# The first core's tokens placed 96 columns later, and the feed-forward on the needed columns only

## The chip, the cores and the metric

The kernel runs on all 8 NeuronCores of one Trainium2 chip. Every core executes the same program on its own data, and no core talks to another. The time is device microseconds of the slowest core. A core has a matrix engine (TensorE, PE in the profile), three engines for elementwise work (VectorE or DVE, ScalarE or ACT, GpSimd or POOL) and a queue that issues DMAs (SyncE, SP). Each engine works through its own list in order, and they wait for each other by semaphores.

## The reference

There are 4 sequences of 1024 tokens with 128 features. What is computed, cut to its core:

```python
xn = layernorm(x)
s = attn(xn)                      # 16 heads of 8, causal in blocks of 32 tokens
y = xn
for l in range(2):                # 8 heads of 64, windows of 64 tokens
    h = shift_token(y)            # half of the features come from the token before
    q, k, v = split(h @ wqkv[l])
    q, k = l2norm(q) * qs[l], l2norm(k) * ks[l]
    q, k = rotary_xpos(q, k)
    y = y + local_attention(q, k, v) @ wo[l]      # own window and the one before
    h = layernorm(shift_token(y)) * g[l] + b[l]
    a, gate = split(h @ w1[l] + b1[l])            # 341 hidden features
    y = y + (a * gelu(gate)) @ w2[l] + b2[l]
return x + s * silu(y)
```

A layer of the second branch looks back by one window and two shifted tokens. So a core that does the second half of a sequence has to compute 132 tokens ahead of its own as well.

## The kernel before

Two cores share a sequence. Each takes 640 tokens, five tiles of 128 (TILES, TOKENS): the first core tokens 0 to 639, the second 384 to 1023. Features lie on partitions and tokens along the free dimension. With 5 tiles in 2 layers there are 10 tile steps i = 0 to 9 (STREAM) of local attention, and each has q_project, k_project, v_project (three matmul records each, on split fp32r operands), q_turn and k_turn (transposes), scores, p_turn, values, o_turn and output on PE, and on DVE q_sum and k_sum (sums of squares), q_multiply and k_multiply (rotary tables), maxima, subtract, normalise and x_add. ACT squares, takes logarithms and exponentials and copies out of PSUM; POOL adds and scales q and k.

Normalising and the feed-forward run over chunks of columns (CHUNKS): 256, 256 and 128 in each layer. The input's steps are n_centre, n_square, n_variance, n_logarithm, n_inverse, n_scale, n_shift; then input_high and input_low split the result for the projections. A feed-forward chunk f (0 to 2 in layer 0, 3 to 5 in layer 1) has f_centre, f_variance, f_ups (three parts, two matmuls each), f_down (three matmuls) on PE, f_square, f_logarithm, f_inverse, f_gate on ACT, f_scale, f_hidden, f_add on DVE. All of these matmuls but the projections are fp32, and each leaves two records in the trace. The other branch has the names that begin with a_. At the end gate_product, gate_tanh and gate join the branches, chunk by chunk, and SP stores each chunk.

The order of each engine's work is written out as a list of steps (PE_STEPS, ACT_STEPS, DVE_STEPS, POOL_STEPS), and so is the PSUM bank of each result (B_Q, B_APROJ and so on). A matmul that takes a bank waits until the bank's last readers are through. SP loads in this order: const, the first chunk of x, two thirds of layer 0's wqkv, vecs, the rotary tables, the other chunks of x, the last third, then the rest. The warm steps are matmuls on a constant whose results nobody reads.

Of the kernel before, what the change touches and what calls it, by code (L numbers as in the profile page):

```python
# [98 lines left out]
B_Y = (4, 0, 5, 7, 6, 0, 1, 5, 6, 0)

B_FSTAT = (0, 2, 3, 1, 6, 0)
B_FUP = (0, 5, 0, 2, 3, 4, 1, 2, 6, 5, 3, 0, 5, 7, 0, 1, 5, 7)
B_FY = (6, 5, 5, 3, 0, 1)
B_FBIAS = (4, 5)
# [4 lines left out]
    warm:12 warm:13 warm:14 warm:15 q_project:0 n_centre:1 q_project:1 n_centre:2 k_project:0 k_project:1
    a_project:0 n_variance:1 n_variance:2 a_project:1 a_project:2 a_project:3 a_project:4 a_project:5 a_project:6  # L110
    a_project:7 v_project:0 v_project:1 a_project:8 q_project:2 q_project:3 k_project:2 k_project:3 a_project:9
    q_turn:0 q_turn:1 f_bias:0 f_bias:1 q_project:4 k_turn:0 a_project:10 a_project:11 k_project:4 v_project:2
    v_project:3 k_turn:1 scores:0 k_turn:2 scores:1 q_turn:2 q_turn:3 p_turn:0 p_turn:1 scores:2 values:0 k_turn:3
    p_turn:2 p_turn:3 o_turn:0 scores:3 output:0 values:1 p_turn:4 p_turn:5 q_turn:4 o_turn:1 values:2 k_turn:4
    output:1 a_scores:0 p_turn:6 p_turn:7 o_turn:2 scores:4 f_centre:0 v_project:4 f_variance:0 values:3 output:2
    f_ups:0 f_ups:1 o_turn:3 f_ups:2 a_scores:1 output:3 f_down:0 a_turn:0 a_turn:1 p_turn:8 p_turn:9 f_centre:1
    a_scores:2 k_project:5 k_project:6 q_project:5 f_variance:1 values:4 a_values:0 a_values:1 q_project:6 f_ups:3
    f_ups:4 f_ups:5 a_values:2 a_output:0 o_turn:4 k_turn:5 q_turn:5 output:4 f_down:1 a_turn:2 f_centre:2
    scores:5 a_output:1 v_project:5 f_variance:2 q_project:7 k_project:7 q_project:8 k_turn:6 q_turn:6 a_values:3
    f_ups:6 f_ups:7 f_ups:8 scores:6 k_project:8 p_turn:10 p_turn:11 f_down:2 v_project:6 values:5 v_project:7  # L120
    q_project:9 a_out_turn:0 p_turn:12 p_turn:13 o_turn:5 k_project:9 q_turn:7 values:6 k_turn:7 v_project:8
    output:5 a_output:2 o_turn:6 scores:7 output:6 a_out_turn:1 v_project:9 q_turn:8 f_centre:3 a_values:4
    f_variance:3 k_turn:8 p_turn:14 k_turn:9 p_turn:15 q_turn:9 scores:8 scores:9 f_ups:9 f_ups:10 f_ups:11
    values:7 p_turn:16 p_turn:17 f_down:3 o_turn:7 values:8 p_turn:18 p_turn:19 output:7 o_turn:8 values:9
    a_scores:3 output:8 o_turn:9 a_out_turn:2 a_out_project:0 f_centre:4 output:9 a_scores:4 f_variance:4
    f_centre:5 a_out_project:1 a_turn:3 f_variance:5 a_out_project:2 a_turn:4 f_ups:12 a_output:3 a_output:4
    f_ups:13 f_ups:14 f_ups:15 f_ups:16 f_ups:17 f_down:4 a_out_turn:3 a_out_turn:4 f_down:5 a_out_project:3
    a_out_project:4
"""
ACT_STEPS = """  # L130
    n_square:0 wqkv_high:0 n_logarithm:0 n_inverse:0 n_shift:0 wqkv_high:1 q_square:0 q_square:1 wqkv_high:2
    k_square:0 n_square:1 n_square:2 norm_floor:0 n_logarithm:1 n_logarithm:2 n_inverse:1 n_inverse:2 k_square:1
# [13 lines left out]
    f_gate:10 f_gate:11 exps:16 exps:17 o_copy:7 exps:18 exps:19 o_copy:8 o_copy:9 f_square:4 a_out_turned:2
    a_kept:0 f_logarithm:4 f_square:5 a_kept:1 f_inverse:4 a_exps:3 f_logarithm:5 f_inverse:5 a_kept:2 a_exps:4
    gate_tanh:0 f_gate:12 f_gate:13 f_gate:14 f_gate:15 f_gate:16 f_gate:17 a_out_turned:3 a_out_turned:4 a_kept:3
    a_kept:4 gate_tanh:1 gate_tanh:2
"""  # L150
DVE_STEPS = """
    constants:0 zeros:0 wqkv_low:0 n_scale:0 input_high:0 input_low:0 wqkv_low:1 q_sum:0 q_multiply:0 q_sum:1
    k_sum:0 k_multiply:0 wqkv_low:2 a_multiply:0 n_scale:1 n_scale:2 a_multiply:1 a_multiply:2 a_multiply:3
# [1 line left out]
    q_multiply:2 q_sum:2 a_multiply:8 input_high:2 a_multiply:9 input_low:2 k_sum:2 q_multiply:3 k_multiply:2
    f_bias_add:0 f_bias_add:1 a_multiply:10 a_multiply:11 q_sum:3 k_sum:3 k_multiply:3 q_multiply:4 maxima:0
    maxima:1 subtract:0 subtract:1 maxima:2 maxima:3 subtract:2 subtract:3 k_sum:4 normalise:0 q_sum:4
    k_multiply:4 maxima:4 maxima:5 subtract:4 subtract:5 normalise:1 maxima:6 maxima:7 subtract:6 subtract:7
    x_add:0 normalise:2 x_add:1 wqkv_low:3 a_maxima:0 wqkv_low:4 a_subtract:0 maxima:8 maxima:9 subtract:8
    subtract:9 f_scale:0 x_add:2 normalise:3 f_hidden:0 f_hidden:1 f_hidden:2 a_maxima:1 a_subtract:1 wqkv_low:5  # L160
    x_add:3 f_add:0 input_high:3 input_low:3 a_maxima:2 a_subtract:2 k_multiply:5 q_sum:5 q_multiply:5 k_sum:5
    f_scale:1 a_spread:0 normalise:4 q_multiply:6 k_sum:6 a_spread:1 f_hidden:3 f_hidden:4 f_hidden:5 q_sum:6
    a_normalise:0 a_spread:2 x_add:4 k_multiply:6 f_add:1 input_high:4 input_low:4 maxima:10 maxima:11 subtract:10
# [1085 lines left out]
```

## Time and profile before

| | us |
|---|---|
| median of 3 runs | 154.06 (153.99 to 154.13) |
| the profiled execution | 154.22 |
| its span, slowest core (5) | 152.4 |
| spans of the 8 cores | 149.3 to 152.4 |
| busy in the span: PE, DVE, ACT, POOL | 140.4, 122.4, 92.8, 62.5 |

The span runs from a core's first to its last instruction; some 1.8 us of the execution lie around it. A matmul's end is modelled, so busy PE is not PE at its peak. The granted clock is TensorE's: 1.00 is 2.4 GHz, 0.50 is 1.2 GHz.

### The profile page before, as it was taken

How to read it: one execution, taken by the hardware profiler on the slowest of the kernel's cores; microseconds unless marked ns; L12 is line 12 of the kernel's file. 1: busy time of each engine (PE TensorE's matmuls, PEld its weight loads, DVE VectorE, ACT ScalarE, POOL GpSimd, SP SyncE). 2: the span in 40 equal slices, each digit the busy share in tenths (PEclk: the TensorE clock that was granted, in tenths of full speed). 3: DMA queues.
4: the chain of work that ended last, by engine and by line, in shares of the span. 5: the costliest groups of instructions: out<-in, count | busy, mean ns of one | idle time of the engine just before them, and what ended most of it. 6: DMA issues, size and time to landing. Idle time of an engine off the chain costs nothing.

```text
span 152.4 us, 4815 instructions; the slowest of 8 cores (149.3 to 152.4 us)
## 1 busy us (share of the span) xinstructions
PE 140.4 (92%) x1809; PEld 116.4 (76%) x1809; DVE 122.4 (80%) x256; ACT 92.8 (61%) x201; POOL 62.5 (41%) x67
## 2 busy tenths in 40 slices
PE   0799799989999999999999989999999999999980
PEld 0798578867888887877788876888988888887860
DVE  3238999988689899767999999999986797466684
ACT  3263868744589344685756855968636964437940
POOL 0059589958693941020466080604787000000000
PEclk9999999955999999999999999999999999999997
DMA  5999965100103100002000003004131000000011
GB/s 70 242 292 322 302 216 127 38 2 15 24 0 74 37 4 0 4 16 54 6 4 0 0 4 76 0 0 113 31 68 43 4 0 4 0 0 4 6 34 52
DMA packets 5734, 8.74 MB, mean 57 GB/s; under 512 B 656, under 2 KB 2832, under 8 KB 5712
## 3 DMA queue, kind: packets, MB, share of 16 engines
q1 hardware_dynamic: 5712, 8.44, 20.6%
q8 instruction: 15, 0.25, 0.7%
q14 instruction: 7, 0.06, 0.1%
HBM read 5.58 MB, written 0.33 MB: 39 GB/s over the span
## 4 chain that ended last, share of the span: by engine, by line
PE 71%; DVE 4%; issue 2%; ACT 1%; DVEq 0%
PE ps L443 54%; PE ps L452 17%; DVE lsplit L966 1%; DVE R L1067 1%; DVE smax L1010 0%; DVE ksin L1002 0%; DVE prob L1019 0%; DVE A_OUT L1081 0%; DVE kcos L1004 0%; ACT A_OUT L762 0%; DVE R L1041 0%; DVE x_in L1083 0%; ACT tanh L859 0%; DVE A_OUT L1076 0%; DVEq L331 0%
## 5 line engine op out<-in xcount | busy, mean ns | idle before, releaser
L443 PE MATMUL ps<-wqkv,lsplit 128*128 128x512 f32 x90 | 27.9, 441 | 0.7 <-DVE lsplit L971 0.5
L443 PEld LDWEIGHTS ps<-wqkv,lsplit 128*128 128x128 f32 x90 | 16.9, 203 | 5.1 <-issue 1.4
L1157 POOL TENSOR_TENSOR kr<-kcos,ksin 128x512 f32<-128x512 f32 x10 | 13.2, 1317 | 14.8 <-DVE kcos L1004 13.2
L1150 POOL TENSOR_TENSOR qr<-qr,rnorm 128x512 f32<-128x512 f32 x10 | 10.6, 1062 | 10.0 <-ACT rnorm L791 9.9
L443 PE MATMUL ps<-fx,w 128*128 128x256 f32 (+3 forms) x72 | 14.7, 350 | 0.0
L1010 DVE TENSOR_REDUCE smax<-ps 128x4 f32<-128x512 f32 x20 | 12.8, 683 | 2.3 <-PE ps L443 2.2
L822 ACT ACTIVATE pT<-ps 128x512 f32<-128x512 f32 x20 | 11.0, 600 | 5.5 <-PE ps L452 5.5
L1145 POOL TENSOR_TENSOR qr<-qcos,qsin 128x512 f32<-128x512 f32 x10 | 12.8, 1278 | 3.5 <-DVE qcos L983 2.9
L698 ACT ACT_TABLE_LOAD x10 | 12.8, 1283 | 0.9 <-PEq L1241 0.7
L1019 DVE TENSOR_TENSOR prob<-ps,smax 128x512 f32<-128x512 f32 x20 | 12.8, 680 | 0.0
L443 PEld LDWEIGHTS ps<-fx,w 128*128 128x128 f32 (+1 forms) x72 | 10.9, 178 | 2.3 <-issue 0.6
L1136 POOL TENSOR_TENSOR kexp<-kR,const 128x512 f32<-128x512 f32 x5 | 5.4, 1091 | 16.1 <-PE ps L443 16.1
L443 PEld LDWEIGHTS ps<-VB,pT 128*64 128x64 f32 x160 | 10.1, 137 | 2.4 <-issue 2.2
L443 PE MATMUL ps<-V,pT 128*64 128x65 f32 x160 | 11.5, 224 | 0.0
L443 PE MATMUL ps<-VB,pT 128*64 128x65 f32 x160 | 11.5, 224 | 0.0
L443 PE MATMUL ps<-oT,wo 128*128 128x128 f32 x80 | 11.2, 282 | 0.0
L827 ACT ACTIVATE oT<-ps 128x512 f32<-128x512 f32 x10 | 6.0, 597 | 8.4 <-PE ps L452 8.4
L1162 POOL TENSOR_TENSOR kr<-kr,rnorm 128x512 f32<-128x512 f32 x10 | 10.5, 1050 | 1.3 <-ACT rnorm L791 1.1
L452 PE MATMUL ps<-const,prob 128*128 128x128 f32 x80 | 10.9, 276 | 0.0
L443 PEld LDWEIGHTS ps<-oT,wo 128*128 128x128 f32 x80 | 9.8, 191 | 1.2 <-issue 0.7
L443 PE MATMUL ps<-kT,qT 64*64 64x128 f32 x320 | 10.5, 269 | 0.0
L443 PEld LDWEIGHTS ps<-V,pT 128*64 128x64 f32 x160 | 10.1, 137 | 0.0
(117 smaller groups left out, 334.5 us busy)
## 6 DMA issues: line engine op xcount, KB each, us to landing
VB<-V SPq DMA_DIRECT2D x19, 130.0 KB, 2.4
wqkv_in<-in_wqkv SPq DMA_DIRECT2D x6, 256.0 KB, 7.0
w_in<-in_w SPq DMA_DIRECT2D x1, 682.0 KB, 9.9
ltab<-in_ltab SPq DMA_DIRECT2D x2, 320.0 KB, 6.7
arot<-in_arot SPq DMA_DIRECT2D x1, 640.0 KB, 9.3
wo<-in_wo SPq DMA_DIRECT2D x1, 512.0 KB, 13.3
awt<-in_awt SPq DMA_DIRECT2D x1, 384.0 KB, 8.4
w<-in_w SPq DMA_DIRECT2D x1, 384.0 KB, 13.8
```

Of the source, the lines that this page charges most:

```text
L443: return nc.tensor.matmul(out_, l, r, start=start, stop=stop, skip_group_check=True)
L452: return nc.tensor.matmul(out_, in_, ident, is_transpose=True, start=True, stop=True, skip_group_check=True)
L698: act.add_instruction(mybir.InstLoadActFuncSet(name=nc.get_next_instruction_name(), engine=mybir.EngineType.Activation, act_func_set_id=wh ...
L822: nc.scalar.activation(pT[:, grp, :], ps[:, B_PT[n], :], ACT.Exp).then_inc(l_exp[grp], 1)
L827: nc.scalar.activation(oT[:], ps[:, B_OT[i], :], ACT.Copy).then_inc(l_oT, 1)
L1010: v.tensor_reduce(smax[:, i % 2, PAIRS * grp:PAIRS * (grp + 1)], ps[:, B_S[2 * i + grp], :].rearrange("p (s k) -> p s k", s=PAIRS), AX_X, ...
L1019: v.tensor_tensor(prob[:, i % 2, grp, :].rearrange("p (s k) -> p s k", s=PAIRS), ps[:, B_S[2 * i + grp], :].rearrange("p (s k) -> p s k", ...
L1136: g.tensor_tensor(kexp[:, t % 2, :].rearrange("p (b h k) -> p b h k", b=BLKS, h=INGRP), tile(kR, t).rearrange("p (b k) -> p b k", b=BLKS). ...
L1145: g.tensor_tensor(qr[:, i % 2, :], qcos[:], qsin[:], ALU.add).then_inc(l_qadd, 1)
L1150: g.tensor_tensor(hd(qr[:, i % 2, :]), hd(qr[:, i % 2, :]), rnorm[:, i % 2, 0:HEADS].unsqueeze(2).broadcast_to([P, HEADS, HD]), ALU.mult). ...
L1157: g.tensor_tensor(kr[:, i % 2, :], kcos[:], ksin[:], ALU.add).then_inc(l_kadd, 1)
L1162: g.tensor_tensor(hd(kr[:, i % 2, :]), hd(kr[:, i % 2, :]), rnorm[:, i % 2, HEADS:2 * HEADS].unsqueeze(2).broadcast_to([P, HEADS, HD]), AL ...
```

## The change

The second core of a sequence keeps its tokens. The first core's 640 columns now hold 96 columns of zeros (LEAD) and tokens 0 to 543, so tokens start at column 96. With that, nobody needs the first 64 columns behind layer 0's feed-forward, or the first 96 behind layer 1's: FCHUNKS gives chunks of 192, 256 and 128 columns in layer 0 and 160, 256 and 128 in layer 1. Input is normalised in chunks of 128, 256 and 256 (ICHUNKS). Local attention still runs over all tiles, with three mask kinds in place of two, and the mask transfer is larger. Two small DVE operations (keep_or_clear) clear the column ahead of the first token on the first core. All four orders and all banks are written anew.

```diff
+LEAD = 96
-CHUNKS = [(t, min(CW, TOKENS - t)) for t in range(0, TOKENS, CW)]
+ICHUNKS = [(0, P), (P, CW), (P + CW, CW)]
+WHOLE = [(t, min(CW, TOKENS - t)) for t in range(0, TOKENS, CW)]
+FCHUNKS = [[(max(t, first), t + w - max(t, first)) for t, w in WHOLE] for first in (WIN, LEAD)]
...
-B_APROJ = (0, 4, 7, 6, 1, 3, 7, 6, 2, 5, 3, 2)
+B_APROJ = (1, 2, 4, 0, 3, 2, 4, 6, 7, 2, 0, 1)
...
-    n_centre:0 warm:0 warm:1 warm:2 n_variance:0 warm:3 warm:4 warm:5 warm:6 warm:7 warm:8 warm:9 warm:10 warm:11
+    n_centre:0 n_variance:0 warm:0 warm:1 warm:2 warm:3 warm:4 warm:5 warm:6 warm:7 warm:8 warm:9 warm:10 warm:11
...
+        def input_chunk(t):
+            return (t + 1) // TPC
+        def split_chunk(n):
+            return (WHOLE if n // NCH else ICHUNKS)[n % NCH]
...
-                pe.wait_ge(n_x, t // TPC + 1)
+                pe.wait_ge(n_x, input_chunk(t) + 1)
...
-                pe.wait_ge(l_split, NCH * L + m // TPC + 1)
+                pe.wait_ge(l_split, NCH * L + (m // TPC if L else input_chunk(m)) + 1)
...
-                    kind = 1 if w else min(m, 1)
+                    kind = 0 if m == 0 else 1 if m == 1 and w == 0 else 2
...
-                start, w = CHUNKS[c]
+                start, w = FCHUNKS[L][c]
...
-                for kind in range(2):
+                for kind in range(3):
...
+            def keep_or_clear(last, r, count):
+                last.then_inc(lead_in, 1)
+                dve.wait_ge(lead_in, count)
+                return v.tensor_scalar(r[64:P, LEAD:LEAD + 1], r[64:P, LEAD:LEAD + 1], keep[64:P], None, ALU.mult)
...
+                if L > 0 and m == 0:
+                    last = keep_or_clear(last, R[2 * L + 1], L + 1)
...
+                if L + 1 < DEPTH and c == 0:
+                    last = keep_or_clear(last, R[2 * L + 2], L + 1)
...
-        start = (core % 2) * LATER
+        start = LATER if core % 2 else -LEAD
...
-    own = (slice(0, SPLIT_AT), slice(HALO, TOKENS))
+    own = (slice(LEAD, LEAD + SPLIT_AT), slice(HALO, TOKENS))
```

PE's order at the start. mean_w with mean_w is a warm step, x_in with centre_w is n_centre, sq with mean_w n_variance, wqkv with lsplit a projection, X with awt an a_project, awt with X an a_values. Before:

```order
L443 MATMUL ps<-x_in,centre_w 128x256
L443 MATMUL ps<-mean_w 128x128 x3
L443 MATMUL ps<-sq,mean_w 128x256
L443 MATMUL ps<-mean_w 128x128 x13
L443 MATMUL ps<-wqkv,lsplit 128x512 x3
L443 MATMUL ps<-x_in,centre_w 128x256
L443 MATMUL ps<-wqkv,lsplit 128x512 x3
L443 MATMUL ps<-x_in,centre_w 128x128
L443 MATMUL ps<-wqkv,lsplit 128x512 x6
L443 MATMUL ps<-X,awt 128x256
```

Now:

```order
L455 MATMUL ps<-x_in,centre_w 128x128
L455 MATMUL ps<-sq,mean_w 128x128
L455 MATMUL ps<-mean_w 128x128 x12
L455 MATMUL ps<-wqkv,lsplit 128x512 x6
L455 MATMUL ps<-mean_w 128x128
L455 MATMUL ps<-x_in,centre_w 128x256 x2
L455 MATMUL ps<-sq,mean_w 128x256 x2
L455 MATMUL ps<-awt,X 32x128 x16
L455 MATMUL ps<-X,awt 128x128 x4
L455 MATMUL ps<-X,awt 128x256 x2
L455 MATMUL ps<-wqkv,lsplit 128x512 x15
```

No warm step stands ahead of the first n_variance any more, only one tile's projections come ahead of the second and third n_centre, and an a_values has moved to the start.

DVE's order ahead of the first maxima (smax) on the same stretch. sq to nt is q_sum or k_sum, qsin and qcos are q_multiply, ksin and kcos k_multiply, rot an a_multiply, smax maxima, prob subtract. Before:

```order
L908 TENSOR_TENSOR rot<-ps,arot 128x128 x2
L988 TENSOR_REDUCE nt<-sq 128x8
L993 TENSOR_REDUCE nt<-sq 128x8
L1002 TENSOR_TENSOR ksin<-ps,lrot 128x512
L1004 TENSOR_TENSOR kcos<-ps,lrot 128x512
L981 TENSOR_TENSOR qsin<-ps,lrot 128x512
L983 TENSOR_TENSOR qcos<-ps,lrot 128x512
L1010 TENSOR_REDUCE smax<-ps 128x4 x2
L1019 TENSOR_TENSOR prob<-ps,smax 128x512 x2
```

Now:

```order
L1000 TENSOR_REDUCE nt<-sq 128x8
L920 TENSOR_TENSOR rot<-ps,arot 128x256 x3
L1014 TENSOR_TENSOR ksin<-ps,lrot 128x512
L1016 TENSOR_TENSOR kcos<-ps,lrot 128x512
L1022 TENSOR_REDUCE smax<-ps 128x4 x2
L1031 TENSOR_TENSOR prob<-ps,smax 128x512 x2
L993 TENSOR_TENSOR qsin<-ps,lrot 128x512
L995 TENSOR_TENSOR qcos<-ps,lrot 128x512
```

The multiplication of q for tile 4 has moved from ahead of the first maxima to behind the first subtract.

PE's order at the end. hid with w is f_down, const with oA a_out_turn, oAT with awt a_out_project. Before:

```order
L443 MATMUL ps<-hid,w 128x256 x3
L452 MATMUL ps<-const,oA 128x128 x2
L443 MATMUL ps<-hid,w 128x128 x3
L443 MATMUL ps<-oAT,awt 128x128 x2
L192 UNCONDITIONAL_BRANCH
```

Now:

```order
L455 MATMUL ps<-hid,w 128x256 x3
L455 MATMUL ps<-oAT,awt 128x128
L464 MATMUL ps<-const,oA 128x128
L455 MATMUL ps<-hid,w 128x128 x3
L464 MATMUL ps<-const,oA 128x128
L455 MATMUL ps<-oAT,awt 128x128
L455 MATMUL ps<-mean_w 128x128
L455 MATMUL ps<-oAT,awt 128x128
L196 UNCONDITIONAL_BRANCH
```

The last transposition now stands behind the last f_down, and a warm step ahead of the last a_out_project.

## Rows read from the trace of the kernel before

**Rows 1.** The page, span and part 1: busy us (share) and count of records.

```profile
span 152.4 us, 4815 instructions; the slowest of 8 cores (149.3 to 152.4 us)
...
PE 140.4 (92%) x1809; PEld 116.4 (76%) x1809; DVE 122.4 (80%) x256; ACT 92.8 (61%) x201; POOL 62.5 (41%) x67
```

**Rows 2.** Stretches of core 5: length, busy us by engine (records), granted clock, DMA share, GB/s.

```profile
28.00:32.00 4.00, 2.94 (x22) 2.43 (x22) 4.00 (x8) 3.33 (x10) 3.25 (x4) 0.85 0.01 2
32.00:36.00 4.00, 4.00 (x15) 3.42 (x14) 3.57 (x12) 1.90 (x5) 3.16 (x3) 0.50 0.00 0
...
40.00:146.00 106.00, 105.01 (x1606) 87.24 (x1599) 89.31 (x182) 68.81 (x142) 37.32 (x35) 1.00 0.09 20
```

**Rows 3.** Order of time, PE: start us, us, instruction; core 5, then core 0.

```profile
37.94 0.41 PE L443 MATMUL ps<-lmask,ident_bf 64*64 64x512 bf16 x4
...
34.85 0.41 PE L443 MATMUL ps<-lmask,ident_bf 64*64 64x512 bf16 x4
```

**Rows 4.** The cores: span and mean granted clock.

```profile
core 0: 149.3 us, clock 0.986
...
core 5: 152.4 us, clock 0.971
```

**Rows 5.** Order of time, DVE: core 5, core 0, and core 5's first maxima.

```profile
13.72 0.69 DVE L988 TENSOR_REDUCE nt<-sq 128x8 f32<-128x512 f32 x1 [0.59 <-ACT sq L768]
...
12.36 0.69 DVE L988 TENSOR_REDUCE nt<-sq 128x8 f32<-128x512 f32 x1 [0.58 <-ACT sq L768]
...
39.29 1.29 DVE L1010 TENSOR_REDUCE smax<-ps 128x4 f32<-128x512 f32 x2 [1.78 <-PE ps L443]
```

**Rows 6.** Groups by form, PE, core 5: count, busy us, mean ns, idle before.

```profile
L443 PE MATMUL ps<-fx,w 128*128 128x256 f32 x32 | 8.1, 389 | 0.0
...
L443 PE MATMUL ps<-fx,w 128*128 128x128 f32 x16 | 2.2, 281 | 0.0
...
L443 PE MATMUL ps<-hid,w 128*128 128x256 f32 x16 | 4.2, 384 | 0.0
...
L443 PE MATMUL ps<-hid,w 128*128 128x128 f32 x8 | 1.3, 284 | 0.0
...
L443 PE MATMUL ps<-awt,X 128*32 128x128 f32 x160 | 5.2, 275 | 0.0
```

**Rows 7.** Order of time, PE, core 5: projections at either clock.

```profile
23.18 3.04 PE L443 MATMUL ps<-wqkv,lsplit 128*128 128x512 f32 x12
...
33.20 4.19 PE L443 MATMUL ps<-wqkv,lsplit 128*128 128x512 f32 x9
```

**Rows 8.** Order of time, core 5, the start; in brackets idle before and its releaser.

```profile
4.68 1.19 PE L443 MATMUL ps<-x_in,centre_w 128*128 128x256 f32 x2 [4.68 <-DMA x_in<-in_xT]
...
5.91 0.39 ACT L706 ACTIVATE sq<-ps 128x256 f32<-128x256 f32 x1 [3.88 <-PE ps L443]
...
6.84 0.69 DVE L913 TENSOR_TENSOR wqkv<-wqkv_in,wqkv 128x512 fp32r<-128x512 f32 x1 [2.92 <-ACT wqkv L747]
...
6.94 1.06 PE L443 MATMUL ps<-sq,mean_w 128*128 128x256 f32 x2
...
12.12 0.93 PE L443 MATMUL ps<-wqkv,lsplit 128*128 128x512 f32 x3
```

**Rows 9.** The page, part 2: GB/s moved in 40 slices of 3.81 us.

```profile
GB/s 70 242 292 322 302 216 127 38 2 15 24 0 74 37 4 0 4 16 54 6 4 0 0 4 76 0 0 113 31 68 43 4 0 4 0 0 4 6 34 52
```

**Rows 10.** Groups by form, DVE and ACT, core 5.

```profile
L899 DVE TENSOR_TENSOR X<-sq,ps 128x256 f32<-128x256 f32 x2 | 0.8, 415 | 1.5 <-ACT sq L717 1.5
...
L899 DVE TENSOR_TENSOR X<-sq,ps 128x128 f32<-128x128 f32 x1 | 0.3, 279 | 0.0
...
L892 DVE MEMSET R<- 64x1 f32 x2 | 0.1, 59 | 0.1
...
L698 ACT ACT_TABLE_LOAD x10 | 12.8, 1283 | 0.9 <-PEq L1241 0.7
```

**Rows 11.** Order of time, PE, core 5, the end.

```profile
147.42 0.61 PE L443 MATMUL ps<-oAT,awt 128*128 128x128 f32 x4
```

More of the change, by code:

```diff
@@ L99 @@
[L99 to L104, printed above, removed]
-PE_STEPS = """
-    n_centre:0 warm:0 warm:1 warm:2 n_variance:0 warm:3 warm:4 warm:5 warm:6 warm:7 warm:8 warm:9 warm:10 warm:11
[L109 to L128, printed above, removed]
@@ L146 @@
[L146 to L149, printed above, removed]
+    n_square:0 n_logarithm:0 n_inverse:0 wqkv_high:0 n_shift:0 wqkv_high:1 q_square:0 k_square:0 n_square:1
+    n_square:2 wqkv_high:2 n_logarithm:1 n_inverse:1 n_logarithm:2 norm_floor:0 n_inverse:2 n_shift:1 n_shift:2
@@ L155 @@
[L155 to L163, printed above, removed]
-    subtract:11 f_scale:2 q_sum:7 q_multiply:7 k_multiply:7 a_normalise:1 k_sum:7 f_hidden:6 f_hidden:7 f_hidden:8
@@ L165 @@
-    maxima:12 maxima:13 subtract:12 subtract:13 f_add:2 input_high:5 input_low:5 a_spread:3 q_sum:8 normalise:5
-    q_multiply:8 k_sum:8 k_multiply:8 k_sum:9 q_sum:9 normalise:6 k_multiply:9 x_add:5 q_multiply:9 x_add:6
-    maxima:14 maxima:15 subtract:14 subtract:15 a_normalise:2 f_scale:3 a_spread:4 maxima:16 maxima:17 maxima:18
-    maxima:19 subtract:16 subtract:17 f_hidden:9 f_hidden:10 f_hidden:11 normalise:7 subtract:18 subtract:19
-    f_add:3 normalise:8 x_add:7 normalise:9 a_maxima:3 x_add:8 a_subtract:3 x_add:9 a_maxima:4 a_subtract:4
@@ L170 @@
-    f_scale:4 f_scale:5 gate_product:0 a_normalise:3 a_normalise:4 f_hidden:12 f_hidden:13 f_hidden:14 f_hidden:15
-    gate:0 f_hidden:16 f_hidden:17 f_add:4 f_add:5 gate_product:1 gate_product:2 gate:1 gate:2
+    constants:0 zeros:0 n_scale:0 input_high:0 input_low:0 wqkv_low:0 wqkv_low:1 q_sum:0 q_multiply:0 k_sum:0
+    k_multiply:0 wqkv_low:2 n_scale:1 n_scale:2 a_multiply:0 a_multiply:1 input_high:1 input_low:1 a_spread:0
+    a_multiply:2 a_multiply:3 a_multiply:4 a_multiply:5 input_high:2 input_low:2 q_sum:1 q_multiply:1 k_sum:1
@@ new lines @@
+    a_maxima:2 f_scale:0 x_add:2 f_hidden:0 f_hidden:1 f_hidden:2 wqkv_low:4 wqkv_low:5 x_add:3 a_subtract:2
+    f_add:0 input_high:3 input_low:3 maxima:8 maxima:9 subtract:8 subtract:9 k_multiply:5 k_sum:5 q_sum:5
+    q_multiply:5 normalise:4 q_sum:6 f_scale:1 a_spread:1 q_multiply:6 k_multiply:6 x_add:4 k_sum:6 f_hidden:3
+    f_hidden:4 f_hidden:5 a_normalise:0 a_spread:2 a_normalise:1 a_spread:3 f_add:1 input_high:4 input_low:4
+    maxima:10 maxima:11 subtract:10 subtract:11 f_scale:2 k_sum:7 k_multiply:7 q_multiply:7 q_sum:7 f_hidden:6
@@ new lines @@
+    f_hidden:7 f_hidden:8 maxima:12 maxima:13 q_multiply:8 subtract:12 q_sum:8 subtract:13 f_add:2 input_high:5
+    input_low:5 k_sum:8 normalise:5 k_multiply:8 q_sum:9 a_normalise:2 q_multiply:9 normalise:6 x_add:5 k_sum:9
+    k_multiply:9 x_add:6 maxima:14 maxima:15 subtract:14 subtract:15 maxima:16 f_scale:3 maxima:17 subtract:16
+    subtract:17 a_spread:4 f_hidden:9 normalise:7 f_hidden:10 f_hidden:11 maxima:18 maxima:19 subtract:18
+    subtract:19 f_add:3 normalise:8 x_add:7 normalise:9 a_maxima:3 a_subtract:3 x_add:8 a_maxima:4 a_subtract:4
```

221 lines of the change are left out of this document (126 added, 95 removed).

## The prediction

> **What bounds the kernel now.** I read the page's busy shares first, then the stretches of equal length, then the spans of the cores, and last the order of time at the start. The page says that TensorE (PE) is busy for 140.4 us of a span of 152.4 us, 92%, with VectorE (DVE) next at 80% [rows 1]. A share is only an average, so the second look is at stretches: from 40 to 146 us PE is busy 105.01 of 106.00 us at a granted clock of 1.00, while DVE has 89.31 [rows 2]. In that stretch whatever PE no longer does should come off the end. Before it, things differ: from 28 to 32 us PE is busy only 2.94 of 4.00 us and DVE 4.00, and from 32 to 36 us the granted clock is 0.50, which is the 1.2 GHz level [rows 2]. There PE waits for DVE, its clock falls, and then PE is the late one.
>
> The reading on which I build most is a landmark: S, the start of scores:0, the first matmul that reads lmask. It stands at 37.94 us on core 5 and at 34.85 us on core 0 [rows 3]; their spans are 152.4 and 149.3 us [rows 4]. From S to the end that is 114.46 us on the one and 114.45 us on the other. So past S all cores run the same PE-paced program, and the 3.1 us between the cores come wholly from ahead of S. The forecast falls into two sums: where S goes, and what happens to the 114.45 us behind it.
>
> Ahead of S I measure from q_sum:0, the first reduction of squares on DVE, which starts at 13.72 us on core 5 and 12.36 us on core 0 [rows 5]. From it to S it is 24.22 us on core 5 and 22.49 us on core 0. On core 5 DVE works on from 13.72 until it waits 1.78 us, to 39.29 us, for the scores [rows 5], so its own work there takes 37.51 - 13.72 = 23.8 us.
>
> **The change part by part.**
>
> *Narrower feed-forward.* A 256-column fx matmul record takes 8.1/32 = 0.253 us and a 128-column one 2.2/16 = 0.138 us [rows 6]: 0.116 us for 128 columns, 0.90 ns a column. Each fp32 matmul leaves two records (72 fx records for 36 f_ups matmuls). A feed-forward chunk has 11 such matmuls (f_centre, f_variance, six f_ups, three f_down), 22 records, so 19.9 ns a column. The first chunk goes from 256 to 192 columns in layer 0 and to 160 in layer 1, 160 columns in all: 3.2 us of PE work, all of it behind S. If only the 12 fx records of a chunk shortened so, it would be 1.7 us; at the whole rate of the wide record (0.253/256) it would be 3.5 us. I take 3.2, because the hid records of f_down fall much alike, from 4.2/16 = 0.263 us to 1.3/8 = 0.163 us [rows 6], and the statistics are the same kind of fp32 matmul.
>
> The Trainium skill (TensorE: Matmul & The Clock Gate, section Back-to-back issue gap) speaks against this part: it says that in a stream of weight loads and matmuls the spacing is set by both, and gives 81 ns at 128 columns and 131 ns at 512. By that slope, 0.13 ns a column, the 160 columns would give back an estimated 0.5 us in place of 3.2 us. The rows above have nearly seven times that slope for these fp32 forms, so the measurement decides here.
>
> *Work moved across S.* PE now does q_project:4, v_project:2 and v_project:3 behind S, and a_values:0 ahead of it. A projection is three records; twelve take 3.04 us [rows 7], so 0.76 us each, 2.28 us for three. a_values is 32 of the 160 records that take 5.2 us [rows 6], 1.04 us. Net 1.24 us of PE work goes from ahead of S to behind it: it makes S earlier where PE sets S, and D, the time from S to the end, longer by 1.24 us.
>
> *The start.* On core 5, PE gets x at 4.68 us and starts q_project:0 at 12.12 us [rows 8]. The first chunk is now 128 columns. (a) 64 KB less at the 242 GB/s of the page's second slice [rows 9] is 0.26 us; between 0 and 0.5, I take 0.2. (b) The chain's ACT and DVE steps get half as wide: n_scale goes from 415 to 279 ns with the width [rows 10], 0.14 us; there are eight such steps (square, logarithm, exponential, scale, two shift copies, two splits): 1.1 us. (c) Two PE steps, 1.19 and 1.06 us for two records each [rows 8], lose by the fx slope 0.23 us each and at most half of themselves; I take 0.6 for both. (d) n_variance:0 no longer stands behind three warm matmuls: the square ended at 5.91 + 0.39 = 6.30 us, the matmul began at 6.94 [rows 8]; 0.6 us. Against that, (e) wqkv_low:0, 0.69 us at 6.84 us under a DVE wait before [rows 8], now follows input_low:0, and q_project:0 needs it: +0.65 us; (f) wqkv_high:0 now precedes n_shift:0 on ACT, partly under n_scale: between 0 and 0.65, I take 0.3. Sum: 0.2 + 1.1 + 0.6 + 0.6 - 0.65 - 0.3 = 1.55, say 1.6 us earlier (0.9 to 2.4). So q_sum:0 starts near 12.1 us on a core like core 5.
>
> *From q_sum:0 to S.* DVE's work up to maxima:0 loses q_multiply:4 and gains a_spread:0. Two 128x512 instructions take 1.29 us [rows 5], so that is -1.29 + 0.645 = -0.65: 23.15 us. S comes 39.29 - 37.94 = 1.35 us ahead of maxima:0, so DVE alone allows S 21.8 us after q_sum:0. PE alone: 24.22 - 1.24 = 23.0 us on a core like core 5, 21.25 us on one like core 0. The lower clock is what separates these two: nine projection records take 4.19 us at the 1.2 GHz level where twelve take 3.04 us at 2.4 GHz [rows 7]. I see no reason that this fall goes away: f_bias and waits for DVE still stand there, only interleaved with projections. For the slowest core I take 22.6 us, towards the end of 21.8 to 23.0 that a slow core showed. S then stands at 12.1 + 22.6 = 34.7 us, 3.2 us earlier than 37.94.
>
> In this stretch PE also waits for the second input chunk: a_project:1 takes the bank of n_centre:1 and so waits for n_scale:1, and v_project:0 and q_project:1 stand behind it. The other DMAs keep their order. The third mask copy on ACT and the larger mask transfer lie ahead of masks:0, whose readers come only at S; I cost them at nothing, under DVE's 23 us, and at 0.6 us (one more 128x512 copy) if ACT is the late one.
>
> *The end and the small additions.* a_out_turn:4 now follows f_down:5, and one warm matmul stands ahead of a_out_project:4. Before, the last two pairs of projection records began at 147.42 us [rows 11], right behind f_down:5. Another transposition, its ACT copy and a warm step come between: 0 to 0.8 us, I take 0.4. Two keep_or_clear operations on DVE, after f_add:0 and x_add:5, wait for their own predecessor; input_high:3 (for k_project:5) and k_sum:9 stand queued behind. The nearest row is a 64x1 memset of 59 ns [rows 10]; I take 0.1 us each with the wait, 0.2, at most 0.6 and at least nothing. ACT gets two more table loads, 1.28 us each [rows 10], near exps:19 and f_square:4. PE has values:9 and output:9 to do meanwhile, so nothing; without that cover up to 1.3 us.
>
> **Sum.** S: -1.6 - 1.6 = -3.2. Behind S: -3.2 + 1.24 + 0.4 + 0.2 = -1.36. Together -4.6 us. The profiled execution took 154.22 us, 1.82 us more than its span and 0.16 us above the median of 154.06. 154.22 - 4.6 = 149.6; against the median 149.5 us.
>
> **The rivals.**
>
> *The start gives nothing.* Chunk 1 lands as late as before and DVE meets the same wait later; the moved PE work is then only shuffled. What is left is -3.2 + 0.6 and perhaps a lost cover: 151.5 us. For it: the long DMA queue ahead of chunk 1. Against it: q_sum:0 hangs on chunk 0 alone, and DVE is 4.00 of 4.00 us busy from 28 to 32 us [rows 2], so earlier work counts.
>
> *PE is not slowed ahead of S.* If no half-level stretch is left, S follows DVE at 21.8 us: another 0.8 us, and with the best start 1.6: 148.0 us.
>
> *The columns give little back* (weight loads set the pace): 3.2 becomes 0.5, 152.2 us. The fx rows speak against it.
>
> *Slower: the clock falls early and stays low.* Between k_project:0 and q_project:1 PE has only short matmuls and waits for DVE's n_scale:1. If its clock falls there and stays at 1.2 GHz up to S, 27 projection records cost 0.466 in place of 0.253 us each, 5.7 us, and the other fp32 matmuls a few more; with the 1.6 us of slow core 5 already counted, S comes some 6.5 us later than I say: 156 us. It turns the gain into a loss once the low stretch costs 4.6 us more than before. For it: one drop stands in the trace after just such a stretch [rows 2]. Against it: from 4.68 us on PE is fed with warm matmuls, and projections follow quickly. The Trainium skill (same page, Part 1) says that the default state is throttled and activity releases it, which agrees with the drop after 28 to 32 us.
>
> **How the numbers follow.** My forecast, 148.6 to 150.7 us: 0.50. No slow stretch, 147.6 to 148.6: 0.13. The start gives nothing, 150.7 to 152.5: 0.20. Little from the columns or a new wait behind S, 152.2 to 153.7: 0.05. Within 0.2% (153.75 to 154.37, about what a measurement of this kernel can tell from no change): 0.03. Slower: 0.09. So faster 0.88. The range 147.6 to 152.5 leaves out the last three and a little of the third.
>
> **What would show it.** Feed-forward: fx records of 192 and 160 columns between 0.138 and 0.253 us. Start: q_sum:0 near 12.1 us, S near 34.7 us on the slowest core. From S to the end near 113.1 us on every core. Wrong: S at 36 us or more, a granted clock of 0.5 in another stretch, or PE idle for more than 1.5 us between 40 us and the end.

## The result, and the profile after

The changed kernel takes 149.66 us (median of 4 runs, 149.13 to 149.80) where the kernel before takes 154.03 us beside it: ratio 0.9716, interval 0.9685 to 0.9746. The forecast was 149.5. The profiled execution took 149.69 us, 1.79 us more than the span of its slowest core, core 6.

The page of the changed kernel, the span and part 1 (as [rows 1]):

```profile
span 147.9 us, 4817 instructions; the slowest of 8 cores (143.4 to 147.9 us)
...
PE 136.2 (92%) x1805; PEld 113.9 (77%) x1805; DVE 118.4 (80%) x258; ACT 94.5 (64%) x204; POOL 62.6 (42%) x67
```

PE still has 92% of the span, with 4.2 us less work in a span 4.5 us shorter: the share alone tells nothing of what happened. The landmarks do. First the order of time of PE and of DVE, S (scores:0) and q_sum:0, in each case core 6 and then core 0 (as [rows 3, 5]):

```profile
35.75 0.41 PE L455 MATMUL ps<-lmask,ident_bf 64*64 64x512 bf16 x4
...
32.87 0.41 PE L455 MATMUL ps<-lmask,ident_bf 64*64 64x512 bf16 x4
```

```profile
12.20 0.69 DVE L1000 TENSOR_REDUCE nt<-sq 128x8 f32<-128x512 f32 x1 [1.32 <-ACT sq L780]
...
11.82 0.69 DVE L1000 TENSOR_REDUCE nt<-sq 128x8 f32<-128x512 f32 x1 [0.86 <-ACT sq L780]
```

The cores of that execution, span and mean granted clock (as [rows 4]):

```profile
core 0: 145.0 us, clock 1.000
...
core 6: 147.9 us, clock 0.971
```

Three differences, slowest core against slowest core, make up the 4.5 us of the span (D is the time from S to the end):

| us | before, core 5 | after, core 6 | gain | predicted |
|---|---|---|---|---|
| start to q_sum:0 | 13.72 | 12.20 | 1.52 | 1.6 |
| q_sum:0 to S | 24.22 | 23.55 | 0.67 | 1.6 |
| D, S to the end | 114.46 | 112.15 | 2.31 | 1.36 |

The first row is the least certain: q_sum:0 starts between 10.23 and 13.06 us on the eight cores, and on their mean the start gains 1.44 us (13.59 to 12.15). D is 112.12 to 112.22 us on all eight cores. From q_sum:0 to S it is 21.02 to 21.05 us on three cores, 21.91 to 21.93 on four and 23.55 on core 6. What separates these three classes stands in the stretches of core 6 (columns as in [rows 2]):

```profile
24.00:26.50 2.50, 2.50 (x21) 2.19 (x21) 2.50 (x7) 2.33 (x7) 1.95 (x3) 1.00 0.05 13
26.50:33.70 7.20, 7.20 (x28) 6.16 (x28) 6.35 (x15) 4.31 (x10) 5.45 (x6) 0.53 0.15 35
40.00:146.00 106.00, 102.39 (x1560) 86.37 (x1558) 89.06 (x192) 69.66 (x147) 36.58 (x34) 1.00 0.11 25
```

From 26.5 to 33.7 us the granted clock is 0.53, nearly all at the 1.2 GHz level, with PE booked busy all the time. Cores 0, 3 and 7 have 1.00 there, cores 1, 2, 4 and 5 one fall of about half that length. The order of time of PE on core 6 shows what stands ahead of the fall:

```profile
23.45 1.33 PE L455 MATMUL ps<-vecs,w_in 128*128 128x1 f32 x12
24.72 0.95 PE L455 MATMUL ps<-wqkv,lsplit 128*128 128x512 f32 x3
25.52 0.60 PE L464 MATMUL ps<-const,qr 128*128 128x128 f32 x4
26.01 1.70 PE L455 MATMUL ps<-vecs,w_in 128*128 128x1 f32 x12
27.57 1.63 PE L455 MATMUL ps<-wqkv,lsplit 128*128 128x512 f32 x3
```

These are f_bias:0 and f_bias:1, two times six fp32 matmuls that stream one column each; the projection behind the second takes 1.63 us, the one ahead 0.95. That became the first theory to test.

### The profile page after: what moved, and what is told of

Read it like the earlier page. It is cut to its first block, busy times and chain, and to the rows that moved or that the text cites. A ratio compares the mean times of both kernels' runs of the same rounds, so it can differ in the third digit from the quotient of the medians.

```text
span 147.9 us, 4817 instructions; the slowest of 8 cores (143.4 to 147.9 us)
## 1 busy us (share of the span) xinstructions
PE 136.2 (92%) x1805; PEld 113.9 (77%) x1805; DVE 118.4 (80%) x258; ACT 94.5 (64%) x204; POOL 62.6 (42%) x67
## 4 chain that ended last, share of the span: by engine, by line
PE 81%; DVE 7%; issue 4%; ACT 3%; DMA 2%; SPq 0%; ACTq 0%; DVEq 0%
PE ps L455 63%; PE ps L464 18%; DMA x_in<-in_xT 2%; DVE wqkv L925 1%; DVE prob L1031 1%; ACT L710 1%; ACT gel L865 1%; DVE smax L1022 1%; DVE R L1087 1%; DVE A_OUT L1103 0%; DVE pA L947 0%; DVE qcos L995 0%; ACT kT L826 0%; ACT sq L780 0%; DVE kcos L1016 0%
## 5 line engine op out<-in xcount | busy, mean ns | idle before, releaser
L455 PEld LDWEIGHTS ps<-wqkv,lsplit 128*128 128x128 f32 x90 | 16.4, 198 | 4.3 <-issue 0.6
L455 PE MATMUL ps<-fx,w 128*128 128x256 f32 (+7 forms) x72 | 13.1, 327 | 0.0
L455 PE MATMUL ps<-VB,pT 128*64 128x65 f32 x160 | 11.3, 223 | 0.3 <-issue 0.2
L455 PEld LDWEIGHTS ps<-fx,w 128*128 128x128 f32 (+1 forms) x72 | 10.2, 178 | 1.4 <-issue 0.5
L780 ACT ACTIVATE sq<-ps 128x512 f32<-128x512 f32 x10 | 6.0, 596 | 7.3 <-PE ps L455 5.5
```

The source lines that it names most:

```text
L455: return nc.tensor.matmul(out_, l, r, start=start, stop=stop, skip_group_check=True)
L780: nc.scalar.activation(sq[:, 0, :], ps[:, B_Q[i], :], ACT.Square).then_inc(l_qsq, 1)
```

## The experiments

Each run is of the changed kernel with one edit, unless it says otherwise; times are medians, ratios are to the kernel before in the same set of runs.

**The columns alone.** Whole feed-forward chunks in the new orders.

```diff
-FCHUNKS = [[(max(t, first), t + w - max(t, first)) for t, w in WHOLE] for first in (WIN, LEAD)]
+FCHUNKS = [[(max(t, first), t + w - max(t, first)) for t, w in WHOLE] for first in (0, 0)]
```

> The changed kernel with the feed-forward over all 640 columns again; orders, banks and input chunks as changed. My theory: 160 columns at 19.9 ns are 3.2 us of PE work behind S (the start of scores:0), so S stays where it is (32 to 36 us by core) and the time from S to the end goes from 112.15 us to about 115.4 us: a time near 152.9 us. Rival (weight loads set the pace of these matmuls): 0.5 us, near 150.2 us. Rival (the gain lies in the orders and the earlier start alone): no change, 149.7 us.

152.78 us, ratio 0.9936 (0.9916 to 0.9957). D is 114.66 to 114.79 us on all cores. The columns are therefore worth 114.72 - 112.15 = 2.57 us, not 3.2. All else that the change does behind S costs 114.72 - 114.45 = 0.27 us (0.38 from the mean of the cores before, 114.34), not 1.84. The theory of this run held, though the columns gave less than its 3.2 us.

**The columns in the kernel before.** Only the chunks of 192 and 160 columns are put into it. On the first core of each pair the feed-forward of the first 64 and 96 columns, which hold tokens there, is left out.

```diff
+FCHUNKS = [[(max(t, first), t + w - max(t, first)) for t, w in CHUNKS] for first in (64, 96)]
-start, w = CHUNKS[c]
+start, w = FCHUNKS[L][c]
```

> The kernel before with chunks of 192 and 160 columns in place of the first 256 in layers 0 and 1, tokens where they were. It leaves out the feed-forward of columns 0 to 63 in layer 0 and 0 to 95 in layer 1. My theory: S stays at 35 to 38 us, from S to the end 114.4 us becomes about 111.2 us, the time about 150.8 us. Rival (in the old order the freed PE time is lost to waits for DVE): 113 us or more from S to the end, the time over 152.5 us.

152.53 us, ratio 0.9921 (0.9880 to 0.9962). D is 113.15 to 113.51 us on the eight cores against 114.19 to 114.46: on the mean the same columns are worth 1.0 us here, and on core 5, which gains most, 1.3. The theory asked for 3.2; the rival's figures came. Stretches from S to the end, the kernel before and then this one, both core 5:

```profile
37.94:152.40 114.46, 109.10 (x1660) 90.30 (x1659) 93.87 (x193) 71.64 (x151) 38.43 (x36) 0.99 0.09 22
```

```profile
37.05:150.20 113.15, 106.73 (x1660) 89.30 (x1659) 93.56 (x195) 70.82 (x151) 39.15 (x37) 0.99 0.10 23
```

PE's work falls by 2.37 us, close to the 2.57, but its time without work grows from 5.36 to 6.42 us; in both cases 4.36 us of it lie behind PE's last record. PE's waits for DVE's prob go from 0.2 to 0.8 us; the rest of the growth lies in short stops. In the new orders the columns cost no such time: PE is without work for 114.71 - 109.08 = 5.63 us with whole columns and for 112.15 - 106.64 = 5.51 us without.

**The first input chunk.** Chunks of 256, 256 and 128 columns as before, new orders.

```diff
-ICHUNKS = [(0, P), (P, CW), (P + CW, CW)]
+ICHUNKS = [(0, CW), (CW, CW), (2 * CW, P)]
```

> The changed kernel with the input chunks of before, 256, 256 and 128, in the changed orders. My theory: q_sum:0 on DVE starts about 1.4 us later than with 128 first (near 13.5 in place of 12.1 us), S follows by about as much less what q and k of tile 1 no longer wait for, so 0.5 to 1.4 us later; from S to the end 112.15 us stays. Time 150.2 to 151.1 us. Rival (the first chunk's width does not matter, as the warm matmuls or the second chunk set the start): S within 0.3 us, 149.7 us. Rival (the second half of the first chunk arriving early helps more than it costs): S earlier, under 149.4 us.

152.13 us, ratio 0.9908 (0.9876 to 0.9939). q_sum:0 starts at 14.53 us on the mean of the cores, in the changed kernel at 12.15, before at 13.59. By these means the small chunk is worth 2.4 us, more than the 1.4 of the theory, and the other edits to the start cost 0.9. Neither is known to better than some tenths: in the other profiled runs that leave the changed kernel's start alone, the mean lies between 11.9 and 12.6 us. S follows by all of it: 36.28 against 33.94 us on the mean. D stays at 112.10 to 112.35.

**The bias steps moved.** Both f_bias steps and their additions go behind S, to where v_project:4 and normalise:1 stand.

```diff
-... f_bias:0 k_project:3 q_turn:0 f_bias:1 q_project:3 ...
+... k_project:3 q_turn:0 q_project:3 ...
-... p_turn:5 v_project:4 output:0 ...
+... p_turn:5 v_project:4 f_bias:0 f_bias:1 output:0 ...
```

> The changed kernel with both f_bias steps (24 matmul records of one column each) moved from ahead of S to behind v_project:4, with the DVE additions that read them. Theory A: the clock falls to 0.5 near 27 us because these matmuls, though booked as busy, give the array almost nothing to do; then no core shows 0.5 between 20 and 40 us, all cores lie at 21 us from q_sum:0 to S or less, S at most 34 us on the slowest core, and the time from S to the end grows by the 2.6 us of the moved work to about 114.7 us. The slowest core then ends near 148.5 us, time near 150.2 us. Theory B: the clock falls because PE waits for DVE ahead of that; then 0.5 still stands in most cores and S on the slowest core stays near 35 us, time near 151.5 us.

153.93 us, ratio 1.0011 (0.9972 to 1.0051): the whole gain of the change is gone. Order of time of PE, and stretches, core 2:

```profile
48.62 3.18 PE L455 MATMUL ps<-vecs,w_in 128*128 128x1 f32 x24 [0.32 <-DVE on L1043]
```

```profile
20.00:40.00 20.00, 16.80 (x152) 13.34 (x152) 19.52 (x36) 16.57 (x38) 18.65 (x19) 1.00 0.26 74
48.00:50.00 2.00, 1.68 (x16) 1.41 (x14) 0.49 (x2) 1.16 (x4) 1.15 (x2) 1.00 0.00 0
50.00:58.00 8.00, 7.59 (x94) 6.78 (x94) 3.10 (x9) 0.60 (x1) 0.89 (x1) 0.57 0.08 19
```

The fall moves along with the bias steps, and q_sum:0 to S is 21.04 to 21.11 us on all cores. But behind S PE sets the pace. There the steps cost their 3.18 us, which no wait for DVE takes up (D is 115.6 us on core 0, where no fall shows between 28 and 66 us, 3.45 more than in the changed kernel), and the low stretch 1.5 to 3.0 us more (D 117.05 to 118.59 on the other seven). The cause held, the forecast of the time did not. Moving could not tell one-column streams from some other trait of these steps, so the next run left them in place.

**The bias steps with more columns.** Place, number and weights of the matmuls stay; each streams 64 columns, of which one is read.

```diff
-last = mm(ps[0:n, B_FBIAS[L], c:c + 1], w1_in[:, L, u:u + n], vecs[:, L, 1:2])
+last = mm(ps[0:n, B_FBIAS[L], c * FB:(c + 1) * FB], w1_in[:, L, u:u + n], vecs[:, L, 1:1 + FB])
+FB = 64
```

> The changed kernel, where each of the 12 matmuls of the bias steps f_bias:0 and f_bias:1 streams 64 columns in place of one (the other 63 are columns of the same vector tile that nobody reads; f_bias_add reads every 64th column). Place, count and weight loads of the steps stay. Theory (the array has next to nothing to do in these one-column matmuls, though PE is booked busy, and the clock falls behind them): the 24 records last about as long as before, there is no half-level stretch between 25 and 36 us on any core, q_sum:0 to S is 21.0 to 21.3 us on all eight, the slowest core's S comes 1 to 2.5 us earlier, time 148.0 to 148.8 us. Rival (the fall comes from the weight loads, from waits around these steps, or from the work ahead of them): the half-level stretch stays on five or more cores, 149.5 to 150.0. A second rival: it goes here and another comes behind S, as when the steps were moved; then D grows over 112.3 on the cores that show it, 149 to 152.

147.95 us, ratio 0.9623 (0.9584 to 0.9662), below the changed kernel's interval. Order of time of PE and a stretch, core 6:

```profile
23.58 1.38 PE L456 MATMUL ps<-vecs,w_in 128*128 128x64 f32 x12
...
26.14 1.38 PE L456 MATMUL ps<-vecs,w_in 128*128 128x64 f32 x12
27.33 0.94 PE L456 MATMUL ps<-wqkv,lsplit 128*128 128x512 f32 x3
```

```profile
26.50:33.70 7.20, 6.89 (x48) 5.31 (x51) 7.07 (x19) 6.39 (x16) 6.67 (x7) 1.00 0.17 38
```

Twelve records take 1.38 us where one-column records took 1.33, so the wider streams cost next to nothing, and the fall is gone: 1.00 on every core, 21.02 to 21.05 us from q_sum:0 to S on all eight. Place, order and weight loads are the same, so the fall hangs on the one-column streams.

**The same in the kernel before.** Only this edit, in the old orders.

```diff
-last = mm(ps[0:n, B_FBIAS[L], c:c + 1], w1_in[:, L, u:u + n], vecs[:, L, 1:2])
+last = mm(ps[0:n, B_FBIAS[L], c * FB:(c + 1) * FB], w1_in[:, L, u:u + n], vecs[:, L, 1:1 + FB])
```

> The kernel before, where the bias matmuls stream 64 columns in place of one, and nothing else. Theory (the fall ahead of S in the kernel before too hangs on these matmuls): no half-level stretch between 26 and 42 us, q_sum:0 to S 21.0 to 21.9 in place of 22.2 to 24.2, S to end 114.3 to 114.5 as before, time 151.2 to 152.8. Rival (there the clock falls for PE's waits for DVE between 28 and 32 us): the half-level stretch stays on five or more cores and q_sum:0 to S is 22.2 to 24.2, time 153.3 to 154.3. A rival between: the fall goes but DVE sets S, q_sum:0 to S 21.9 to 22.2.

152.32 us, ratio 0.9899 (0.9863 to 0.9935), and no core shows the half level ahead of S: the theory held. So the change is worth as much with the fall taken from both kernels (ratios 0.9899 and 0.9623, a quotient of 0.972) as with it (0.9716). From q_sum:0 to S it is now 21.04 to 21.77 us, and the spread has another cause. On cores 0 and 1 the clock is 1.00 in this stretch, yet they take 21.76 and 21.77. Order of time of DVE and POOL around input_high:2, core 1 and then core 3, which takes 21.04:

```profile
27.74 1.27 POOL L1147 TENSOR_TENSOR qr<-qcos,qsin 128x512 f32<-128x512 f32 x1
...
28.17 0.93 DVE L968 CAST lsplit<-R 128x128 fp32r<-128x128 f32 x1
28.97 1.26 POOL L1159 TENSOR_TENSOR kr<-kcos,ksin 128x512 f32<-128x512 f32 x1
...
29.21 1.17 DVE L973 TENSOR_TENSOR lsplit<-R,lsplit 128x128 fp32r<-128x128 f32 x1
...
27.85 0.22 DVE L968 CAST lsplit<-R 128x128 fp32r<-128x128 f32 x1
27.91 1.28 POOL L1147 TENSOR_TENSOR qr<-qcos,qsin 128x512 f32<-128x512 f32 x1 [0.53 <-PE ps L453]
```

The same CAST takes 0.22 us when it starts ahead of a POOL TENSOR_TENSOR and 0.93 us when that is under way: it ends as POOL's ends (29.10 and 29.01). These 0.71 us are nearly all of the 0.73 us between the two cores. The Trainium skill (SBUF — State Buffer, section SBUF: two separate sides) says that GpSimd and certain VectorE operations share a pair of ports by an exclusive lock, which whoever starts first holds for its whole instruction; these rows agree. Cores 4 to 7 have the short CAST but a granted clock of 0.81, between the two levels, from about 22.5 to 38 us, and take 21.7; there D is 114.57 to 114.81, a little over the 114.3 to 114.5 of the theory. That the clock of 0.81 is what costs them the time is likely, but no run tried it.

**What sets S.** On top of the wide bias steps k_project:4 goes behind scores:0.

```diff
-... a_project:10 a_project:11 k_project:4 scores:0 q_project:4 ...
+... a_project:10 a_project:11 scores:0 k_project:4 q_project:4 ...
```

> The kernel with 64 columns in the bias matmuls (147.95 us, q_sum:0 to S 21.04 and S to end 112.15 us on all cores), where k_project:4, three records or 0.76 us by the rows, moves from ahead of scores:0 to behind it on PE. Theory of the prediction's step (PE paces both sides of S, so work moved across S is given at one side and taken at the other): q_sum:0 to S 20.2 to 20.4, S to end 112.8 to 113.0, time 147.7 to 148.2. Rival (the projection falls into waits for DVE behind S and is hidden there): q_sum:0 to S as in the theory, S to end under 112.6, time 147.2 to 147.6. Second rival (S hangs on DVE or ACT, not on PE): q_sum:0 to S over 20.8, S to end 112.1 or more, time 147.9 to 148.8.

148.90 us, ratio 0.9679 (0.9642 to 0.9715). S does not come earlier, 21.02 to 21.05 us after q_sum:0, while D grows from 112.13 to 112.23 (wide bias alone) to 112.83 to 112.99: the second rival, whose range of time ended at 148.8. The work is paid for behind S and buys nothing ahead of it, because PE now waits there. Order of time of PE, core 4:

```profile
33.46 0.41 PE L456 MATMUL ps<-lmask,ident_bf 64*64 64x512 bf16 x4 [0.62 <-DVE rot L921]
```

The last run takes that wait on: on DVE a_multiply:9, the reader of the bank that scores:0 takes, goes ahead of q_multiply:3.

```diff
-k_multiply:2 a_multiply:8 q_multiply:3 q_sum:3 a_multiply:9 a_multiply:10 ...
+k_multiply:2 a_multiply:8 a_multiply:9 q_multiply:3 q_sum:3 a_multiply:10 ...
```

> The kernel with 64 columns in the bias matmuls and k_project:4 behind scores:0 (148.9 us, q_sum:0 to S 21.03, S to end 112.87), where on DVE a_multiply:9 stands ahead of q_multiply:3 and q_sum:3 in place of behind them, three instructions or about 2 us of DVE work earlier. There PE waits 0.62 us for a DVE rot instruction before it can start scores:0. Theory (scores:0 waits for the bank that a_multiply:9 reads, so DVE's order sets S, and PE's work is late only 0.6 us before that): q_sum:0 to S 20.4 to 20.6, S to end as before this edit, time 148.2 to 148.5. Rival (another DVE instruction or ACT's turned copies hold S as long): q_sum:0 to S 20.9 to 21.1, time 148.6 to 149.1. Second rival: S comes earlier, but DVE's maxima behind it do not, and S to end grows by as much: q_sum:0 to S 20.4 to 20.6, S to end 113.3 to 113.5, time 148.7 to 149.1.

148.29 us, ratio 0.9621 (0.9584 to 0.9657). q_sum:0 to S is 20.41 to 20.44 us on all cores, 0.61 us less, the length of the wait; D is 112.86 to 113.03. The theory held, and in time the two moves together gain nothing over the wide bias steps alone (0.9621 against 0.9623):

```profile
32.84 0.41 PE L456 MATMUL ps<-lmask,ident_bf 64*64 64x512 bf16 x4
```

**A table load.** gate_tanh:0 moves on ACT from ahead of o_copy:8 to behind a_exps:4, next to the other gates, which takes away two of the twelve table loads.

```diff
-... exps:18 exps:19 gate_tanh:0 o_copy:8 ...
+... exps:18 exps:19 o_copy:8 ...
-... a_exps:4 f_gate:12 ...
+... a_exps:4 gate_tanh:0 f_gate:12 ...
```

> The changed kernel, where only gate_tanh:0 moves on ScalarE, from ahead of o_copy:8 to behind a_exps:4, next to the other gate functions: two of the twelve table loads of 1.28 us go, one of them the one at 132.5 us that stands in the chain with 0.95. Theory: half to all of that 0.95 comes back behind S, D 111.2 to 111.7, time 148.7 to 149.2. Rival: PE had other work under it or gate_tanh:0 itself comes late now for a_out_project: D 112.0 to 112.6, time 149.5 to 150.1.

149.27 us, ratio 0.9698 (0.9650 to 0.9746), not told from the changed kernel's by the time. By the landmark it is: D is 111.79 to 111.89 us on all cores, 0.33 us less than 112.15. The theory asked for 0.5 to 0.95 and the rival for nothing; two loads fewer are worth less than the one load's place in the chain, and more than the nothing that I had put down.

**Fewer warming steps.** warm:8 to warm:11 are left out.

```diff
-... warm:6 warm:7 warm:8 warm:9 warm:10 warm:11 q_project:0 ...
+... warm:6 warm:7 q_project:0 ...
```

> The changed kernel with eight warming matmuls at the start in place of twelve. On the slowest core the first projection starts at 10.59 us, when the last warming record ends, while its weights are there at about 9.97. Theory: the projection and q_sum:0 come 0.4 to 0.6 us earlier and S with them, q_sum:0 at 11.6 to 11.8 on that core, time 149.1 to 149.4. Rival: the warming matmuls keep the clock up, and with fewer of them a half-level stretch appears before 14 us: the projection is no earlier or its records last longer, time 149.7 to 151.

149.60 us, ratio 0.9701 (0.9648 to 0.9755), not told from the changed kernel. The first projection starts 0.2 us earlier on the mean of the cores (10.34 against 10.54 us), q_sum:0 does not (12.25 against 12.15). The rival shows on part of the cores. Order of time of PE, the first two projections on core 6 of the changed kernel, then on cores 0 and 4 of this one:

```profile
10.59 1.64 PE L455 MATMUL ps<-wqkv,lsplit 128*128 128x512 f32 x6
```

```profile
9.68 2.10 PE L454 MATMUL ps<-wqkv,lsplit 128*128 128x512 f32 x6
...
11.26 2.90 PE L454 MATMUL ps<-wqkv,lsplit 128*128 128x512 f32 x6 [1.25 <-DVE wqkv L924]
```

On cores 4 and 5 these six records take 2.90 us, 0.48 each, the pace of the 1.2 GHz level (0.47 by [rows 7]), and on cores 0, 1 and 3 they take 2.1 us. q_sum:0 comes latest on cores 4 and 5, at 13.55 and 13.54 us. In the changed kernel the six take 1.63 to 1.79 us on the seven cores that have them in one row. So the last four warm steps are not for nothing: with all twelve no core shows the slow pace there.

**Together.** First three edits, whose diffs stand above (wide bias, late gate_tanh:0, fewer warming steps), and then the two of them that paid:

> The three edits together: 64 columns in the bias matmuls, gate_tanh:0 late, eight warming matmuls. If each does what its theory says, the sum is -0.9 to -1.7 for the clock, -0.5 to -0.9 for the table load and -0.3 to -0.5 for the start: 146.6 to 148.0 us. If only the clock moves: 148.0 to 148.8. If the fall only moves on to a place behind S: 148.5 to 151.

> The two edits that paid alone: 64 columns in the bias matmuls and gate_tanh:0 late. If they add up: q_sum:0 to S 21.0 and S to end 111.8 us on all cores, time 147.5 to 147.8, under the 147.95 us of the first edit alone. If not: S to end 112.1 or a half-level stretch at a new place, 147.9 to 149.

The three: 147.80 us, ratio 0.9624 (0.9571 to 0.9677). The two: 147.67 us, ratio 0.9600 (0.9567 to 0.9633), with q_sum:0 to S at 21.02 to 21.06 and D at 111.78 to 111.88 us on all cores. The landmarks add up. By the median this is the fastest version seen, 2.0 us below the changed kernel; from the three edits it is not told by the time.

## Why the prediction came out, step by step

The time was met, 149.5 against 149.66, but by two misses of nearly one size: S came 1.05 us later than forecast (35.75 against 34.7), and D was 0.95 us shorter (112.15 against 113.1). They have different causes, so that they cancel is luck.

*The start: right in its sum.* q_sum:0 was forecast near 12.1 and came at 12.20 us. Its parts were each too small: the 128-column chunk, terms (a) to (c), was put at 1.9 us and measured 2.4; the rest, (d) to (f), was put at a loss of 0.35 and measured 0.9. Here too the two errors offset each other. The rival that the start gives nothing fell with it.

*From q_sum:0 to S: missed.* I took 22.6 us between a DVE bound of 21.8 and a PE bound of 23.0. Both ends were wrong. DVE's end is 21.04, for two reasons. I had read DVE's 23.8 us as its own work, but in the kernel before that held a CAST and a subtraction held up by POOL. Order of time of DVE, kernel before, core 5:

```profile
27.47 0.90 DVE L966 CAST lsplit<-R 128x128 fp32r<-128x128 f32 x1
...
28.50 1.17 DVE L971 TENSOR_TENSOR lsplit<-R,lsplit 128x128 fp32r<-128x128 f32 x1
```

Core 3 of the kernel before with wide bias steps shows 0.22 for that CAST. In the changed kernel the same steps, on twice the columns, take 0.28 and 0.86 us. And I had tied S to maxima:0, 1.35 us ahead of it, where S hangs on a_multiply:9: moving that step alone on DVE moved S by 0.61 us. PE's end is passed by 0.55 us, because a low stretch of 7.2 us on one core costs 23.55 - 21.05 = 2.5 us. That the half level would stay was right, and f_bias was one of the two causes that I named for it; with 64 columns in either kernel the half level is gone ahead of S, so f_bias is the cause that the runs single out, and the waits for DVE, the other, are not. That PE's moved work makes S earlier was wrong at full clock: DVE's order sets S there.

*The clock rival.* "PE is not slowed ahead of S" was priced at 148.0 us. With the fall taken away by an edit it is 147.95, but the terms differ here as well: the price has q_sum:0 near 11.3, S 21.8 us later and D at 113.1, and the slowest core of that run has 12.62, 21.05 and 112.23.

*Behind S: missed in two terms.* The columns gave 2.57 us in place of 3.2. PE's records did shorten as I read the slope. Groups by form, PE, core 6 (as [rows 6]):

```profile
L455 PE MATMUL ps<-fx,w 128*128 128x256 f32 x16 | 4.0, 384 | 0.0
L455 PE MATMUL ps<-fx,w 128*128 128x128 f32 x16 | 2.2, 282 | 0.0
...
L455 PE MATMUL ps<-fx,w 128*128 128x192 f32 x8 | 1.5, 332 | 0.0
L455 PE MATMUL ps<-fx,w 128*128 128x160 f32 x8 | 1.3, 309 | 0.0
```

0.19 and 0.16 us a record lie between 0.14 and 0.25. Added up form by form the feed-forward's records lose 2.9 us, but only 2.4 us of PE's busy time went (109.08 to 106.64 from S to the end, with whole and with narrowed chunks), since the profile books neighbouring records as overlapping. The estimate of 0.5 us by the slope of the Trainium skill's page (TensorE: Matmul & The Clock Gate, section Back-to-back issue gap) is off by more. The other term is the +1.84 for moved work, tail and small additions: it measured +0.27. The price itself is sound, as k_project:4 alone added 0.7 us to D. So the new orders gave back about 1.5 us behind S that I had not looked for. Groups by form from S on, the kernel before on core 5 and then the changed kernel with whole columns on core 2, say where that shows:

```profile
L443 PE MATMUL ps<-wqkv,lsplit 128*128 128x512 f32 x48 | 14.4, 421 | 0.7 <-DVE lsplit L971 0.5 <-DVE prob L1019 0.2
L443 PE MATMUL ps<-oT,wo 128*128 128x128 f32 x80 | 11.2, 282 | 0.0
L443 PE MATMUL ps<-awt,X 128*32 128x128 f32 x160 | 5.2, 275 | 0.0
```

```profile
L455 PE MATMUL ps<-wqkv,lsplit 128*128 128x512 f32 x58 | 16.9, 414 | 0.3 <-DVE lsplit L983 0.2
L455 PE MATMUL ps<-oT,wo 128*128 128x128 f32 x80 | 10.8, 277 | 0.0
L455 PE MATMUL ps<-awt,X 128*32 128x128 f32 x128 | 4.1, 275 | 0.0
```

The moved work is there: nine projection records more (a tenth began ahead of S) and 32 a_values records less, and over all forms the busy times add up to 140.2 us in place of 138.9, close to the 1.24 that I priced. But PE's busy time is 109.08 us against 109.10: in the new orders the profile books records of different forms as overlapping by that much more. Which of the many moves did that was not tried. The two additional table loads, which I had put at nothing, have a price by the run above: with two loads fewer D is 0.33 us shorter. The old orders show the other side: there the columns alone gave 1.0 us on the mean of the cores, and PE's lost time grew by 1.1 on core 5.

*A sign that could not tell.* PE is without work for 5.5 us between 40 us and the end, over the 1.5 that I named as a sign of being wrong. But the kernel before has 112.40 - 107.04 = 5.4 us there, most of it behind PE's last record (4.4 us before, 4.0 now).

## What to carry to other kernels

Read a stretch by its landmarks on every core: three sums that are each the same on all cores, or fall into classes, tell more than a busy share. Where the granted clock falls, look at what PE streamed just ahead, not only at whether it was booked busy; spare columns in very narrow matmuls were almost free here and worth over 1%. And before taking an engine's busy time as a bound, compare each instruction with its own kind: one that takes four times as long as another of its form, as the CAST did here, may be held up by another engine.
